# Normalisation of half a group of heads as three jobs in consecutive half steps, its product on GpSimd in the phase without a mask

**Profile.** One profiled execution on the slowest core, in us unless ns is written; L12 is line 12 of the kernel. 1 busy time (PEld: TensorE's weight loads), 2 busy tenths in 40 slices (PEclk: granted clock), 3 DMA queues, 4 the chain that ended last, 5 costly groups with the idle time before them and its releaser, 6 DMA issues. The chain is left out here.

```text
span 5043.4 us, 51729 instructions
## 1 busy us (share of the span) xinstructions
PE 4067.8 (81%) x18612; PEld 1856.9 (37%) x18612; DVE 2498.9 (50%) x5090; ACT 1540.4 (31%) x2233; POOL 759.7 (15%) x608
## 2 busy tenths in 40 slices
PE   4498889589889689889778888757867999966888
PEld 2233345323345323345423344435441221133444
DVE  5466551466561366552356653264736666462224
ACT  1144431144531144441134532002012444531110
POOL 0242020233020233020223011000011110020000
PEclk8689899779899889899869889979976776686556
DMA  1423100333100233200133200000002221001000
GB/s 37 82 41 53 22 31 1 45 47 49 20 26 14 34 52 46 28 9 31 25 53 54 29 9 31 18 34 0 0 22 27 26 30 18 11 12 41 0 0 17
DMA packets 73614, 141.87 MB, mean 28 GB/s; under 512 B 19845, under 2 KB 26054, under 8 KB 70854
## 3 DMA queue, kind: packets, MB, share of 16 engines
q1 hardware_dynamic: 67142, 129.57, 15.5%
q10 hardware_dynamic: 6210, 8.92, 0.5%
HBM read 43.72 MB, written 4.19 MB: 9 GB/s over the span
## 5 line engine op out<-in xcount | busy, mean ns | idle before, releaser
L849 ACT ACTIVATE dec_probs<-scores 128x1024 f32<-128x1024 f32 (+3 forms) x768 | 607.6, 810 | 657.7 <-PE scores L784 422.7
L896 DVE TENSOR_REDUCE dec_maxima<-ring 128x1 f32<-128x512 f32 (+3 forms) x1280 | 602.7, 524 | 273.4 <-PE ring L752 269.3
L781 PE MATMUL scores<-dec_stack_q,dec_stack_k 97*128 97x512 bf16 (+3 forms) x1536 | 456.4, 366 | 66.5 <-DMA dec_stack_q<-dec_shift_rows 57.8
L896 DVE TENSOR_REDUCE s_maxima<-ring 128x1 f32<-128x512 f32 x512 | 328.0, 685 | 197.3 <-PE ring L752 196.9
L752 PE MATMUL ring<-dec_hi 16*128 16x128 bf16 (+3 forms) x2304 | 270.6, 306 | 141.7 <-DVE dec_maxima L896 112.9
L1262 POOL TENSOR_TENSOR rstd<-mean_square,powers 128x8 f32<-128x8 f32 (+1 forms) x42 | 69.2, 1648 | 2061.9 <-DVE mean_square L1244 1441.3
L800 PE MATMUL heads_ps<-dec_probs,dec_values 128*17 128x512 f32 (+3 forms) x3072 | 369.8, 556 | 0.2
L849 ACT ACTIVATE s_probs<-scores 128x1024 f32<-128x1024 f32 x256 | 257.3, 1023 | 282.4 <-PE scores L781 276.8
L781 PEld LDWEIGHTS scores<-dec_stack_q,dec_stack_k 97*128 97x128 bf16 x1536 | 137.0, 103 | 474.3 <-issue 268.4
L1384 DVE TENSOR_TENSOR dec_probs<-scores,main_rows 128x512 f32<-128x512 f32 x128 | 88.6, 692 | 384.6 <-PE scores L1353 384.6
L889 DVE TENSOR_REDUCE dec_maxima<-ring 128x4 f32<-128x512 f32 x256 | 165.0, 687 | 167.8 <-PE ring L752 167.3
(11 more groups left out here) (427 smaller groups left out, 6112.3 us busy)
## 6 DMA issues: line engine op xcount, KB each, us to landing
dec_stack_q<-dec_parts SPq DMA_DIRECT2D x192, 128.0 KB, 6.5
dec_stack_k<-dec_parts SPq DMA_DIRECT2D x192, 128.0 KB, 7.0
main_rows<-main_rows SPq DMA_DIRECT2D x128, 128.0 KB, 2.3
dec_hi<-dec_parts SPq DMA_DIRECT2D x224, 32.0 KB, 6.1
s_stack_q<-s_parts SPq DMA_DIRECT2D x48, 128.0 KB, 6.5
s_stack_k<-s_parts SPq DMA_DIRECT2D x48, 128.0 KB, 7.1
dec_parts<-in_w_down SPq DMA_DIRECT2D x4, 1024.0 KB, 4.8
dec_stack_q<-in_w_gate SPq DMA_DIRECT2D x4, 1024.0 KB, 4.7
```

What stands on the lines that cost most here:

```text
L781: ins = pe.matmul(T.scores[:, unit % 2, u, c0:HALF], T.stack_k[0:ROWS, g % 2, j, i * P:(i + 1) * P], T.stack_q[0:ROWS, g % 2, j, h * HALF ...
L849: act.activation(T.probs[:, n % 2, 2 * a:2 * a + 2, c0:HALF], T.scores[:, unit % 2, :, c0:HALF], ACT.Exp, scale=scale).then_inc(s["exp_don ...
L896: ins = dve.tensor_reduce(T.maxima[:, source, i, j:j + 1], bank(job + (u,))[:, at:at + cols], AX.X, ALU.max, negate=True)
```

**Timings so far.**

| what | value |
|---|---|
| time, median of 3 runs | 5055.07 us (5054.34 to 5069.86) |
| profiled execution, time | 5045.31 us |
| profiled execution, span | 5043.4 us, granted TensorE clock 0.822 |
| busy: TensorE, VectorE, ScalarE, GpSimd | 4067.8, 2498.9, 1540.4, 759.7 us |
| job `n` on VectorE, 80 times: transpose, reciprocal, product, transpose | 0.702, 0.254, 0.692, 0.711 us (medians) |
| subtraction of the same size (128x512 f32) on GpSimd (line 696) | 1.155 us (median) |
| maxima reduction of 128x512 in the self-attention | 0.685 us (mean) |
| causal attention, all layers | between 192 and 2960 us |
| self-attention | between about 3780 and 4424 us |

**Computes.**

```python
def sdpa(q, k, v, bias):                    # decoder layer, causal bias
    scale = q.shape[-1] ** (-0.5)
    s = jnp.einsum('bhqd,bhkd->bhqk', q, k) * scale + bias
    p = jax.nn.softmax(s, axis=-1)
    return jnp.einsum('bhqk,bhkd->bhqd', p, v)
...
scores = jnp.einsum('bhqd,bhkd->bhqk', q, k) / np.sqrt(HEAD_DIM)   # second level
attn = jax.nn.softmax(scores, axis=-1)
out = jnp.einsum('bhqk,bhkd->bhqd', attn, v)
out = jnp.transpose(out, (0, 2, 1, 3)).reshape(B, T, C)
out = out @ w_out + b_out
return residual + out
```

**Patch.** The job `n` becomes three jobs with a stage number, put into three half steps that follow one another: the first transpose; the reciprocal; the second transpose. The product follows the reciprocal on VectorE in the causal form. In the other form it is done by GpSimd, which takes it in the order of the plan among its own jobs.

```diff
             if late and late[-1][0] == "o":
-                waiting.append((3, ("n",) + late[-1][1:]))
+                waiting += [(3 + k, ("n",) + late[-1][1:] + (k,)) for k in range(3)]
...
-    plan += late + [job for _, job in waiting] + [("n", G - 1, NH - 1)]
+    plan += late + [job for _, job in waiting] + [("n", G - 1, NH - 1, k) for k in range(3)]
...
+        by_block = T.turn[:, :].rearrange("p (b r) -> p b r", r=32)
+
+        def scale_heads(eng):
+            eng.tensor_tensor(by_block, by_block, T.inverse[:, :].unsqueeze(2).to_broadcast([P, HALF // 32, 32]),
+                              ALU.mult).then_inc(s["normal"], 1)
...
-                    dve.transpose(T.turn[:, :], T.heads_sb[:, h, :]).then_inc(s["turned"], 1)
-                    dve.wait_ge(s["turned"], done)
-                    dve.reciprocal(T.inverse[:, :], by_block[:, :, HD]).then_inc(s["inverse"], 1)
-                    dve.wait_ge(s["inverse"], done)
-                    dve.tensor_tensor(by_block, by_block, T.inverse[:, :].unsqueeze(2).to_broadcast([P, HALF // 32, 32]),
-                                      ALU.mult).then_inc(s["normal"], 1)
-                    dve.wait_ge(s["normal"], 2 * done - 1)
...
-                    dve.transpose(T.heads_out[:, g % 4, halves(h)], T.turn[:, :]).then_inc(s["normal"], 1)
+                    h, stage, done = job[2], job[3], norms[job[1:3]]
+                    if stage == 0:
+                        dve.wait_ge(s["heads_raw"], NH * g + h + 1)
+                        if done > 1:
+                            dve.wait_ge(s["normal"], 2 * done - 2)
+                        dve.transpose(T.turn[:, :], T.heads_sb[:, h, :]).then_inc(s["turned"], 1)
+                    elif stage == 1:
+                        dve.wait_ge(s["turned"], done)
+                        dve.reciprocal(T.inverse[:, :], by_block[:, :, HD]).then_inc(s["inverse"], 1)
+                        if rope:
+                            dve.wait_ge(s["inverse"], done)
+                            scale_heads(dve)
+                    else:
+                        dve.wait_ge(s["normal"], 2 * done - 1)
...
+                        dve.transpose(T.heads_out[:, g % 4, halves(h)], T.turn[:, :]).then_inc(s["normal"], 1)
...
                 if job[0] == "c" and not on_vector(job):
                     link(pool, job)
+                elif job[0] == "n" and job[3] == 1 and not rope:
+                    pool.wait_ge(s["inverse"], norms[job[1:3]])
+                    scale_heads(pool)
```

More of the change, by code:

```diff
@@ L631, in wide_attention @@
     splits = {job[1:]: n + 1 for n, job in enumerate(j for j in plan if j[0] == "split")}
-    norms = {job[1:]: n + 1 for n, job in enumerate(j for j in plan if j[0] == "n")}
+    norms = {job[1:3]: n + 1 for n, job in enumerate(j for j in plan if j[0] == "n" and j[3] == 0)}
     turns = {job[1:]: n + 1 for n, job in enumerate(j for j in plan if j[0] == "t")}
@@ L915, in _ @@
                 elif what == "n":
[L917 to L921, removed]
-                    dve.transpose(T.turn[:, :], T.heads_sb[:, h, :]).then_inc(s["turned"], 1)
-                    dve.wait_ge(s["turned"], done)
-                    dve.reciprocal(T.inverse[:, :], by_block[:, :, HD]).then_inc(s["inverse"], 1)
-                    dve.wait_ge(s["inverse"], done)
-                    dve.tensor_tensor(by_block, by_block, T.inverse[:, :].unsqueeze(2).to_broadcast([P, HALF // 32, 32]),
-                                      ALU.mult).then_inc(s["normal"], 1)
-                    dve.wait_ge(s["normal"], 2 * done - 1)
-                    if g >= 4:
-                        for n in (2 * h, 2 * h + 1):
-                            consumed(dve, ("y", g // 4 - 1, n))
-                    dve.transpose(T.heads_out[:, g % 4, halves(h)], T.turn[:, :]).then_inc(s["normal"], 1)
+                    h, stage, done = job[2], job[3], norms[job[1:3]]
[12 more added lines that the diff above has]
+                        dve.wait_ge(s["normal"], 2 * done - 1)
+                        if g >= 4:
+                            for n in (2 * h, 2 * h + 1):
+                                consumed(dve, ("y", g // 4 - 1, n))
+                        dve.transpose(T.heads_out[:, g % 4, halves(h)], T.turn[:, :]).then_inc(s["normal"], 1)
                 elif what == "y":
```

**After the run.** The kernel now needs 3.5% less time.

| what | before | after |
|---|---|---|
| time, median (in the runs of this comparison, 4 each) | 5054.7 us | 4880.05 us (4868.73 to 4889.6) |
| ratio, 95% interval | | 0.9649 (0.9618 to 0.9679) |
| span of the profiled execution | 5043.4 us | 4866.8 us |
| mean granted TensorE clock | 0.822 | 0.859 |

The account below looks back on a forecast made before the run. TensorE was taken to run both wide attention phases, waiting only where VectorE frees a bank late. Gains of 60 us clock and 7 us stalls in the self-attention and near 58 us in the decoder, about 125 together, gave 4930 us (4860 to 5025).

Parts of the forecast that it names:

- Its mechanism: Both wide attention phases: shorter VectorE absences, at most about 1.0 us, shorten TensorE's stalls and keep the clock up behind most.
- Most 2 us stalls become several of under half a microsecond: TensorE's waits behind normalisations, both attention phases: most 2 us stalls were expected to split into several under half a microsecond.
- The stall term: Less TensorE waiting: 7 us in the self-attention; 8 us a decoder layer, of which two thirds were taken, four times.
- The clock term of the self-attention: Self-attention: 256 us at 0.50 would take 164 at full clock, so up to 92 us gained; 60 was taken.
- The discount: Self-attention: only two thirds of the possible 92 us of clock gain, 60 us, was counted.
- The causal phases: 40 us of lowered clock a layer: Decoder: 40 us of lowered clock a layer, worth 14, plus 8 us of stalls; two thirds, four times, near 58 us.
- Short stalls that still drop the clock: Counter-case, with GpSimd's slower product: three short stalls still drop the clock, time ends at 5060 us; chance of slower 0.04.
- GpSimd's slower product as a danger: Counter-case, with short stalls: self-attention VectorE waits for GpSimd's product, about 1.15 us; time ends at 5060 us; slower 0.04.

**Why the prediction was right.**

The forecast was 125 us less, and 175 us less was measured. Its mechanism holds and its size was too small: the clock is worth more than was forecast, and the waiting less.

**The main cause.** In the kernel before, the normalisation of a half group holds VectorE for 2.4 us; TensorE runs out of free banks and stands idle for 2.03 us; the granted clock then falls to 0.50, the 1.2 GHz level, and in the self-attention it stays there, in five of six cases, for 27 to 102 us. With the normalisation in three pieces the idle at this place is mostly 0.33 to 0.44 us and the clock stays at 1.00. The self-attention's time at 0.50 fell from 410 to 121 us and its length from 662 to 549 us; the four causal phases went from 1727 to 1652 us. That it is the clock and not VectorE's absence was shown, for the self-attention, by leaving the normalisation in one piece and giving TensorE eight useless matmuls to run in the gap: the phase shrank from 662 to 571 us and the kernel from 5053 to 4951 us, with 114 us at 0.50.

**"Most 2 us stalls become several of under half a microsecond."** Right for the self-attention: 0.33 to 0.44 us behind most normalisations, 0.61 behind one, 0.87 behind the first, which met the lower clock. In the causal phases, where the product stays on VectorE and the middle piece is longer, they are up to 0.75 us, once 0.87.

**The stall term: 7 us less waiting in the self-attention, 21 in the causal phases.** Wrong in the first and too large in the second. TensorE waits for the maxima 58.7 us in the self-attention, where it had waited 52.5, and 127.3 instead of 139.1 in the causal phases. At the upper clock level TensorE works faster and meets VectorE more often (113 waits in the self-attention instead of 67); many short waits replaced a few long ones.

**The clock term of the self-attention: 256 us at 0.50, worth 92 us, of which two thirds were taken.** This is the term that was mis-sized. The discount was for falls that would remain, and behind the normalisations none remained: after the first 170 us of the phase no lower clock is on record. The 256 us were short as well: they are the windows of 8 us that lie at 0.50 as a whole, and with the partly lowered ones it was 283 us. The price was about right: 289 us less at 0.50, times 0.36 (two half steps take 3.11 us at the upper level and 4.86 at the lower, and 1 - 3.11 / 4.86 = 0.36), makes 104 of the 113 us measured.

**The causal phases: 40 us of lowered clock a layer and 8 us of waiting, two thirds of it, four times, 58 us.** 75 were measured. Their time at 0.50 fell from 545 to 388 us, 39 us a layer; at the price of the self-attention that makes 57, and 12 us less waiting make 69. So here too nearly the whole clock term came, without the discount of a third. Of the 388 us some 300 lie ahead of the first normalisation of each phase, before and after alike, where the change does nothing.

**Short stalls that still drop the clock, the danger that the forecast named.** In the self-attention they did not. In the causal phases eight falls, of 3 to 17 us, still follow within 9 us of the start of a normalisation. In five of them the longest idle, 1.0 us, waits for a transfer (the row shifts that go into the stacked queries) and not for VectorE, and the kernel before has five such falls too. One of them, on TensorE; in the third line the matmuls already take 0.61 us:

```profile
2757.61 0.60 PE L787 MATMUL scores<-dec_stack_q,dec_stack_k 97*128 97x512 bf16 x2 [1.01 <-DMA dec_stack_q<-dec_shift_rows]
...
2760.45 0.39 PE L758 MATMUL ring<-dec_hi 16*128 16x512 bf16 x2 [0.62 <-DVE dec_maxima L895]
...
2762.94 0.61 PE L758 MATMUL ring<-dec_hi 16*128 16x512 bf16 x2 [0.32 <-DVE dec_maxima L902]
```

Only three, of 3.4 us each, come behind waits for VectorE alone, of 0.33 to 0.75 us. No run filled the stalls of the causal phases, so the share of the clock in them rests on the traces; but they took 1729 us with the split left out and only the product moved, and 1660 us with the split alone, against 1727 before and 1652 after.

**GpSimd's slower product as a danger.** It did no harm and no good. The product takes 1.05 us there instead of 0.69, beside two reductions, and VectorE waited for it 3.5 us in all 16 normalisations together (this row of the cost by line is of the kernel after; behind the second bar stands the idle time and what ended it):

```profile
L940 DVE STREAM_TRANSPOSE s_heads_out<-s_turn 128x512 f32<-128x512 f32 x16 | 11.4, 710 | 3.7 <-POOL s_turn L706 3.5
```

With the split and the product on VectorE the kernel took 4883 us, with the product on GpSimd 4880. With the product on GpSimd and no split it took 5012 us against 5053, though the stalls grew to 2.4 us: the self-attention had 319 us at 0.50 instead of 410. That fits the clock as the cause of the time, but why longer stalls brought fewer falls there stays open.

The Trainium skill, on the page "TensorE: Matmul & The Clock Gate", section "HAM oscillation — how this bites in real kernels", has idle gaps of TensorE between bursts of matmuls as what puts its clock back to the lower level, and a loop that keeps it busy as the remedy. This trace agrees on the cause and not on the size: gaps of 2.03 us, from VectorE, were enough in six of six cases, where the page has longer ones, from DMA; the measurement decides. The section "A second HAM failure mode: psum-queue depth-cycling" of the same page has frequent short idles between groups of matmuls that cycle through PSUM banks as a second cause. This trace agrees in part: idles of 0.33 to 0.44 us for a free bank left the clock of the self-attention at 1.00, and three falls of 3.4 us in the causal phases came behind idles of 0.33 to 0.75 us.

**What to carry to other kernels.**

A stall of TensorE costs its length plus what its clock loses behind it, and the second can be far larger: here some 2 us against 3 to 102 us at half the clock. So look for the longest wait in the list of waits and at the clock in the window behind it, and not for the largest total: this change left the totals nearly as they were and took 3.5% off the time. A long job on a helper engine that frees TensorE's buffers is best cut into pieces with the freeing work between them; which engine runs a piece mattered little.

**What the runs showed of the hardware.**

The clock, once down, stayed down while TensorE was busy without a pause. In the self-attention before, from 3960 to 3992 us, TensorE was busy for 8.00 of every 8 us at 0.50; the kernel after held 1.00 with 6.90 to 7.33 us busy of 8. A full busy share was here a sign of the lower level, and that level hid itself: at 0.50 the normalisation, the first of the phase apart, caused almost no wait (0 to 0.5 us), because TensorE, with two half steps in 4.86 us instead of 3.11, was slow enough for VectorE to keep up.

Stalls of one length did not always have one effect. All six of 2.03 us at the upper level in the self-attention before had a fall within 3 to 5 us of the start of the normalisation, but only five of seven of 2.43 us with the normalisation in one piece and its product on GpSimd. Nor did the falls last equally long: in the causal phases before, 16 of 18 stalls of 2.04 to 2.2 us had a fall, and 15 of these falls lasted 3 to 14 us, one 37 us, against 27 to 102 us for five of the six in the self-attention. Why they differ stays open. In the self-attention after, no idle of up to 1.3 us behind a normalisation had a fall; the last fall of that phase, at 3783.5 us, comes ahead of the first normalisation, at idles of 1.76 us (for a transfer) and 0.94 us.
